# GpSimd's second scattered transfer waits for the first in a sequence's last four tiles

## The chip, the cores and the metric

The kernel runs on one core of a Trainium2 chip (trn2). The metric is the device time of one execution in microseconds (us). The engines are TensorE (PE in the rows, PEld for its weight loads), VectorE (DVE), ScalarE (ACT), GpSimd (POOL) and SyncE (SP), each with an instruction stream of its own. They wait for one another on semaphores. SP, ACT and POOL also issue DMA transfers.

## What is computed

One transformer layer over 4 sequences of 1024 tokens, 256 wide, in float32:

```
x = x + attention(layernorm(x))      # 16 heads, low-rank queries and keys, rotary part, causal
x = x + ffn(layernorm(x))            # softmax router over 16 experts, the best 2 of them, plus a shared expert
```

The router picks two experts for each token. Only those two expert results count for the token, weighted by their softmax values. The kernel therefore sorts the tokens by expert first: for each of its two experts a token's normalised row is written to that expert's list in HBM, and the expert stage reads the lists in blocks of 128 rows.

## The kernel before, in words

The 4096 tokens are 32 tiles of 128 tokens, 8 tiles to a sequence. The main part is a loop over sections t = 0 to 31. Section t works on several tiles at once: the attention of tile t, the input projections of tile n = t + 2, the output projection of tile p = t - 1, and the shared expert, the router and the lists of tile q = t - 2. Within a section TensorE goes through units of heads. A tile that stands later in its sequence sees more keys and has more units: the first tile of a sequence has 2, the last four have 16 each (`UNITS`). The order within a section is written out by hand: tables (`FIRST_TILE` to `LONG`, lines 87 to 97) say at which unit each side job falls due. In a sequence's last four tiles (`LONG`) the output projection of tile p falls due at unit 7 and the shared expert's `down` job of tile q at unit 10. After the last section the expert stage follows, and then the sum over the results.

GpSimd's part of a section (`section` in its block, lines 2145 to 2176) in a sequence's last four tiles, in the order of its instruction stream:

1. `out_lo(p, 1)` (line 2107): the low half of tile p's second attention output; SP then transposes `os_` to `oT`, which the output projection reads.
2. `rope(n)` (lines 2091 to 2103): the rotary part of tile n's queries and keys.
3. `picks(q)` (lines 2117 to 2120) and `hidden_lo(q)` (line 2111): the router's choice as a mask, and the low half of the shared expert's hidden values, which SP transposes to `hT` for `down`.
4. `norm(t + 4, p)` (lines 711 to 762): two layer norms; they wait for statistics of DVE, which come after the output projection of tile p.
5. `expert_rows(p)` (lines 2125 to 2128) and `out_lo(t, 0)` (line 2107).
6. `scatter(q)` (lines 2131 to 2141): it waits for `down(q)` and for the pair of two tiles ago, copies the places to `slot` (line 2137), and issues two indirect DMAs (line 2140) that write the tile's 128 rows of 1028 bytes to the list of each row's first expert and then to that of its second.
7. In some sections the weights of one to three experts are split into two halves (`split_expert`, lines 2066 to 2071): one in sections 14, 20 and 28, two in 15, 21, 22, 23 and 29, three in 30. In section 13 an all-reduce over the partitions (line 2173) stands here.

The first tile of the next sequence has another order: there `picks` and `hidden_lo` come before `out_lo(p, 1)` (line 2148).

A pair's two transfers count on one semaphore, `scattered[par]`, with par = q % 2; each adds 16 when it has landed. Those who wait on it are the scatter of tile q + 2, the norm that next writes the buffer `xs2[:, par]`, and at the end SP (lines 640 and 663), before it reads the lists.

Of the kernel before, what the change touches and what calls it, by code (L numbers as in the profile page):

```python
# [32 lines left out]
TB = S // P  # L33
# [3 lines left out]
E, I_E, TOPK = 16, 176, 2  # L37
# [26 lines left out]
def has(t):  # L64
    return 0 <= t < NT
# [32 lines left out]


OTHER_SCALES = 3  # L100


def places_in(t):
# [4 lines left out]
def due(name, tile, t, k, sub):  # L108

    if not has(tile):  # L110
        return False
    return (k, sub) == (None, None) if not has(t) else places_in(t)[name] == (k, sub)
# [24 lines left out]
def hi_count(name, n):  # L137

    return OPENING_HI.index((name, n)) + 1 if n < 2 else 3 * n + 1 + ("lat", "q0", "q1").index(name)
# [25 lines left out]
def build(nc, x, wqaT, wqb_peT, wqb_nopeT, wkva, wkT, wvT, wo, gateT, wgu, wd, wsg, wsd,  # L165
# [3 lines left out]
    with ctx:  # L169
# [3 lines left out]
        def sem(name):  # L173
            return ctx.enter_context(nc.semaphore(name))
# [119 lines left out]
        scattered = [sem(f"scattered{k}") for k in range(2)]  # L294
# [475 lines left out]
        def _(pe_):  # L770
# [73 lines left out]
            def side_bank(name, tile):  # L844

                if JOB[name, tile] > 0:
                    pe_.wait_ge(s.side_free, JOB[name, tile])
# [15 lines left out]
            def latent(n):  # L863
                if n == OTHER_SCALES:
                    side_bank("lat", n)
                    pe_.wait_ge(s.amax_ready, 1)
                    mm(f_ps[:, 2 * C:2 * C + 4], ones32[:, :], amax[:, A_O:A_R + 1], True, True)
                project(n, "lat", NQ, 2 * C)
# [603 lines left out]
        def _(dve):  # L1472
# [32 lines left out]
            def scales(cols, bound=None):  # L1505
                src = amax_all[:, cols] if bound is None else bound
                link(dve.tensor_scalar(amax_all[:, cols], src, 1e-30, None, ALU.max))
                link(dve.tensor_scalar(wamp[:, cols], amax_all[:, cols], 1.0 / (WMAX if bound is None else WBOUND), None, ALU.mult))
                link(dve.reciprocal(winv[:, cols], wamp[:, cols]))
# [68 lines left out]
            def other_scales():  # L1578
                dve.wait_ge(s.hi_q, hi_count("lat", OTHER_SCALES))
                scales(slice(A_O, A_R + 1), f_ps[:, 2 * C:2 * C + 4])  # L1580
                dve.tensor_scalar(f_out, wamp[:, A_KV:A_KV + 1], wamp[:, A_O:A_O + 1], f_root, ALU.mult, ALU.mult)
                dve.tensor_scalar(f_sgh, wamp[:, A_SG:A_SG + 1], 0.5, None, ALU.mult)
                link(dve.tensor_scalar(f_sd, wamp[:, A_SG:A_SG + 1], wamp[:, A_SG:A_SG + 1], 0.5 / HSCALE, ALU.mult, ALU.mult))
                link(dve.tensor_scalar(f_sd, f_sd, wamp[:, A_SD:A_SD + 1], None, ALU.mult))
                dve.sem_inc(s.scales, 1)
# [158 lines left out]
            def side(t, k=None, sub=None):  # L1744
                n, p, q = t + 2, t - 1, t - 2
                if due("lat", n, t, k, sub):
                    if n == OTHER_SCALES:
                        other_scales()
# [302 lines left out]
        def _(pool):  # L2051
# [79 lines left out]
            def scatter(q):  # L2131

                par = q % 2
                pool.wait_ge(s.side_free, JOB["down", q] + 1)
                if has(q - 2):
                    pool.wait_ge(scattered[par], 16 * TOPK * (q // 2))
                pool.tensor_copy(slot[:, par, :], slot_f[:, :]).then_inc(s.slot_done, 1)
                pool.wait_ge(s.slot_done, q + 1)
                for k in range(TOPK):
                    pool.indirect_dma_start(lists, bass.IndirectOffsetOnAxis(slot[:, par, k:k + 1], 0), xs2[:, par, k, :],  # L2140
                                            None).then_inc(scattered[par], 16)

# [2 lines left out]
            def section(t):  # L2145
# [22 lines left out]
                if has(q):  # L2168
                    scatter(q)
# [25 lines left out]
            norm(pool, NT + 4, NT - 1)  # L2195
            expert_rows(NT - 1)
            scatter(NT - 2)
            for n in range(5, 11):
                send(n, n)
            picks(NT - 1)  # L2200
            hidden_lo(NT - 1)
            for n in range(11, 15):
                send(n, n)
            scatter(NT - 1)
            for n in range(15, EARLY):
                send(n, n % XG)
# [54 lines left out]
```

## Time and profile before

| what | value |
|---|---|
| time, median of 3 runs | 1592.62 us (1591.97 to 1592.9) |
| the profiled execution | 1592.03 us, span 1589.2 us |
| PE busy | 1463.6 us (92% of the span) |
| DVE busy | 1210.4 us (76%) |
| ACT busy | 1009.7 us (64%) |
| POOL busy | 988.4 us (62%) |
| mean granted TensorE clock | 0.982 of full speed |

The span runs from the first to the last instruction of one execution that the hardware profiler took; the profiled execution's time holds a little more than its span. Busy time is the sum over an engine's instructions. The chain of waits is followed back from the last instruction, at each step to whatever released it; its shares say on which engines the end of the kernel depended. An engine's idle time in front of an instruction is put down to what ended it. For an indirect DMA on POOL the instruction and the transfer are two things in the rows: the instruction's row stands on POOL's timeline, the bytes in the DMA columns of a stretch.

### The profile page before, as it was taken

The numbers are of one execution on the slowest core, as the hardware profiler recorded it, in microseconds if no ns is written. First come the engines' busy times: TensorE is split into PE (matmuls) and PEld (weight loads), VectorE is DVE, ScalarE is ACT, GpSimd is POOL, SyncE is SP. The second block draws the span as 40 slices with busy tenths as digits, with TensorE's granted clock in tenths as the row PEclk, the third lists the DMA queues.
The fourth block names the chain that finished last, engine by engine and source line by source line (L and its number), as shares of the span: only waits on it lengthen the run. The fifth ranks groups of instructions, "written<-read, shape, count | busy, mean of one in ns | idle before, by whom it ended". The sixth has DMA issues, their size and how long they took to land.

```text
span 1589.2 us, 44790 instructions
## 1 busy us (share of the span) xinstructions
PE 1463.6 (92%) x16413; PEld 1082.6 (68%) x16414; DVE 1210.4 (76%) x2657; ACT 1009.7 (64%) x2399; POOL 988.4 (62%) x1567
## 2 busy tenths in 40 slices
PE   9879999998899999998999999989999999979990
PEld 3557777776667777776677777766777767657770
DVE  6877778987778887877777778877777788556666
ACT  3666667666567666765676667666666666547770
POOL 4477755452878556576878678758786582444450
PEclk9999999999999999999999999999999999989995
DMA  7456933313554331234543123254532311448518
GB/s 214 83 113 162 167 71 67 60 20 71 100 104 74 71 61 31 50 66 84 109 88 71 35 53 65 46 93 78 99 64 42 65 27 31 107 126 249 148 58 320
DMA packets 331075, 144.66 MB, mean 91 GB/s; under 512 B 278546, under 2 KB 321589, under 8 KB 330872
## 3 DMA queue, kind: packets, MB, share of 16 engines
q1 hardware_dynamic: 305296, 104.57, 33.0%
q10 hardware_dynamic: 18664, 20.52, 4.5%
q0 software_dynamic: 6912, 16.83, 3.5%
q8 instruction: 132, 2.16, 0.6%
q14 instruction: 71, 0.58, 0.1%
HBM read 47.04 MB, written 29.53 MB: 48 GB/s over the span
## 4 chain that ended last, share of the span: by engine, by line
PE 70%; DVE 9%; ACT 6%; DMA 5%; issue 4%; SPq 1%; another core or an unknown queue 1%; POOL 1%; ACTq 0%; DVEq 0%; POOLq 0%
PE of_ps L772 28%; PE s_ps L772 25%; PE t_ps L969 15%; DMA qT<-work 3%; DVE pT L1828 2%; ACT probs L1304 2%; ACT pT L1179 1%; ACT work L1182 1%; DVE smax L1801 1%; DVE weights L2037 1%; PE of_ps L1094 1%; PE t_ps L1080 1%; DMA work<-y_exp 1%; DVE work L1625 1%
## 5 line engine op out<-in xcount | busy, mean ns | idle before, releaser
L1828 DVE TENSOR_TENSOR pT<-t_ps,pT 128x512 f16<-128x512 f32 (+3 forms) x688 | 411.0, 598 | 146.6 <-ACT pT L1179 138.4
L1179 ACT CAST pT<-t_ps 128x512 f16<-128x512 f32 (+3 forms) x688 | 355.6, 517 | 239.3 <-PE t_ps L969 238.5
L772 PE MATMUL s_ps<-kT,qT 128*128 128x512 f16 (+3 forms) x2112 | 473.0, 336 | 4.0 <-DMA qT<-work 4.0
L969 PE MATMUL t_ps<-id,probs 128*128 128x128 f32 x2304 | 378.7, 279 | 22.3 <-ACT probs L1304 8.5
L969 PEld LDWEIGHTS t_ps<-id,probs 128*128 128x128 f32 x2304 | 256.9, 141 | 105.9 <-issue 46.4
L772 PEld LDWEIGHTS of_ps<-ckv,pT 128*128 128x128 f16 x6912 | 241.0, 98 | 41.3 <-DVE o_sb L1657 9.5
L772 PE MATMUL of_ps<-ckv,pT 128*128 128x64 f16 x6912 | 257.8, 193 | 7.1 <-DVE o_sb L1657 6.5
L772 PEld LDWEIGHTS s_ps<-kT,qT 128*128 128x128 f16 x2112 | 202.8, 98 | 72.7 <-DMA qT<-work 4.9
L1304 ACT ACTIVATE probs<-s_ps,nmax 128x640 f32<-128x640 f32 (+3 forms) x256 | 245.9, 961 | 0.1
L772 PE MATMUL of_ps<-weights,xT 128*128 128x128 f16 (+1 forms) x930 | 198.0, 349 | 19.0 <-DVE work L1625 8.6
L1790 DVE TENSOR_REDUCE nmax<-s_ps 128x1 f32<-128x640 f32 (+3 forms) x200 | 192.4, 962 | 17.4 <-PE s_ps L772 16.9
L1182 ACT ACTIVATE work<-of_ps,fac 128x512 f16<-128x512 f32 (+2 forms) x152 | 93.8, 617 | 114.4 <-PE of_ps L772 108.3
L2107 POOL TENSOR_TENSOR os_<-o_sb,os_ 128x512 f16<-128x512 f32 x60 | 70.3, 1171 | 151.1 <-ACT os_ L1179 142.5
L772 PEld LDWEIGHTS of_ps<-weights,xT 128*128 128x128 f16 x930 | 77.4, 98 | 94.5 <-DVE work L1625 11.1
L1309 ACT ACTIVATE probs<-s_ps,nmax 128x128 f32<-128x128 f32 (+3 forms) x256 | 135.4, 540 | 0.0
L2091 POOL TENSOR_TENSOR work<-work,sin_sb 128x544 f32<-128x544 f32 x60 | 96.1, 1601 | 34.3 <-ACT work L1182 20.5
L772 PE MATMUL s_ps<-maskbf,idbf 128*128 128x128 bf16 x512 | 112.4, 220 | 0.0
L1805 DVE TENSOR_REDUCE nmax<-s_ps 128x1 f32<-128x512 f32 (+2 forms) x160 | 95.2, 628 | 2.5 <-PE s_ps L772 2.2
L772 PE MATMUL of_ps<-weights,oT 128*128 128x256 f16 x768 | 89.1, 273 | 4.0 <-DVE work L1625 2.6
L772 PE MATMUL s_ps<-wgu_sb,pT 128*128 (+1 forms) x480 | 85.8, 315 | 0.4 <-ACT pT L1179 0.3
L1801 DVE TENSOR_REDUCE smax<-s_ps 128x1 f32<-128x512 f32 x128 | 82.5, 681 | 1.9 <-PE s_ps L772 1.9
L772 PEld LDWEIGHTS of_ps<-weights,oT 128*128 128x128 f16 x768 | 73.6, 98 | 14.3 <-DVE work L1625 3.0
(243 smaller groups left out, 2352.6 us busy)
## 6 DMA issues: line engine op xcount, KB each, us to landing
wgu_sb<-wgu ACTq DMA_DIRECT2D x8, 704.0 KB, 5.1
work<-lists SPq DMA_DIRECT2D x40, 128.5 KB
qT<-lists SPq DMA_DIRECT2D x40, 128.5 KB
x<-x SPq DMA_DIRECT2D x32, 128.0 KB
dense<-den SPq DMA_DIRECT2D x32, 128.0 KB
weights<-dense ACTq DMA_DIRECT2D x1, 4096.0 KB
qT<-y_exp SPq DMA_DIRECT2D x16, 256.0 KB, 6.4
work<-y_exp SPq DMA_DIRECT2D x16, 256.0 KB, 8.2
```

The source lines that it names most:

```text
L772: return pe_.matmul(o, a, b, start=start, stop=stop)
L969: last = pe_.transpose(t_ps[:, h, c * P:(c + 1) * P], probs[:, u % 2, g * L + j * P:g * L + (j + 1) * P], id32[:, :])
L1179: return act.copy(o, i)
L1182: return act.activation(o, i, ACT.Copy, scale=factor)
L1304: act.activation(probs[:, par, 0:L], s_flat[:, 1024 * par:1024 * par + L], ACT.Exp, bias=nmax[:, par, 0:1], accum_out=ssum[:, t % 2, u:u + ...
L1309: last = act.activation(probs[:, par, g * L:(g + 1) * L], s_flat[:, base:base + L], ACT.Exp, bias=nmax[:, par, g:g + 1], accum_out=ssum[:, ...
L1790: dve.tensor_reduce(nmax[:, par, 0:G], view, AX_X, ALU.max, negate=True).then_inc(s.max_ready, 1)
L1801: last = dve.tensor_reduce(smax[:, par, h:h + 1], bank[:, 0:(j1 - j0) * P], AX_X, ALU.max, negate=True)
L1805: last = dve.tensor_reduce(nmax[:, par, h * n:(h + 1) * n], view, AX_X, ALU.max, negate=True)
L1828: dve.tensor_tensor(pT[:, u % 2, 1, h, 0:w], t_ps[:, h, 0:w], pT[:, u % 2, 0, h, 0:w], ALU.subtract).then_inc(s.lo_p, 1)
L2091: st_.do(pool.tensor_tensor(rot2[:, :, k:ROPE:2], pe_of(n)[:, :, 1 - k:ROPE:2], sin_b, ALU.mult))
L2107: pool.tensor_tensor(os_[:, 1, :], o_sb[:, :], os_[:, 0, :], ALU.subtract).then_inc(s.lo_o, 1)
```

## The change

Before the second transfer of a pair, in the tiles q with q % 8 in 2, 3, 4, 5, GpSimd waits until the first transfer of that pair has landed. As q = t - 2, these scatters stand in the sections of a sequence's last four tiles: 16 of the 32 pairs. The count is 16 for each of the `TOPK` = 2 transfers of the q // 2 earlier pairs of this parity, plus 16 for the first of this pair.

```
+LONE = (2, 3, 4, 5)
...
                 pool.wait_ge(s.slot_done, q + 1)
                 for k in range(TOPK):
+                    if k > 0 and q % TB in LONE:
+
+                        pool.wait_ge(scattered[par], 16 * (TOPK * (q // 2) + k))
                     pool.indirect_dma_start(lists, bass.IndirectOffsetOnAxis(slot[:, par, k:k + 1], 0), xs2[:, par, k, :],
                                             None).then_inc(scattered[par], 16)
```

## Rows read from the trace of the kernel before

**Rows 1.** The page: busy time by engine; the chain that ended last, by engine.

```profile
PE 1463.6 (92%) x16413; PEld 1082.6 (68%) x16414; DVE 1210.4 (76%) x2657; ACT 1009.7 (64%) x2399; POOL 988.4 (62%) x1567
...
PE 70%; DVE 9%; ACT 6%; DMA 5%; issue 4%; SPq 1%; another core or an unknown queue 1%; POOL 1%; ACTq 0%; DVEq 0%; POOLq 0%
```

**Rows 2.** TensorE's waits: engine line waited for: us in total, times, longest.

```profile
PE of_ps L772 <- DMA x2T<-xs: 4.5, 2, 2.3
PE s_ps L772 <- DMA qT<-work: 4.0, 3, 2.0
```

**Rows 3.** The chain in order of time, section 6: start, us, what.

```profile
304.58 0.47 PE t_ps L969 x4
...
307.38 0.58 PE t_ps L969 x4
```

**Rows 4.** GpSimd's timeline, sections 6 and 31: start, us, instruction, idle before.

```profile
302.65 1.09 POOL L2140 DMA_INDIRECT lists<-xs,slot  x1 [0.29 <-POOL slot L2137]
304.05 0.98 POOL L2140 DMA_INDIRECT lists<-xs,slot  x1 [0.30 <-issue]
...
1339.57 0.97 POOL L2140 DMA_INDIRECT lists<-xs,slot  x1 [0.30 <-issue]
```

**Rows 5.** Stretches after section 6's pair: last columns are PEclk, DMA share, GB/s.

```profile
306.75:307.00 0.25, 0.25 (x15) 0.25 (x12) 0.25 (x2) 0.25 (x1) 0.00 (x0) 1.00 1.32 494
307.00:307.25 0.25, 0.25 (x14) 0.25 (x9) 0.25 (x1) 0.25 (x3) 0.00 (x0) 1.00 0.04 0
```

**Rows 6.** SyncE's waits: line waited for: us in total, times, longest.

```profile
SPq L489 <- DVEq L1928: 8.2, 1, 8.2
...
SPq L640 <- DMA lists<-xs,slot: 4.8, 1, 4.8
```

**Rows 7.** Line 640 alone: duration ns min/median/max, first and last start us.

```profile
L640 SPq EVENT_SEMAPHORE  x1: 17/17/17, 1342.4 to 1342.4; - x1
```

**Rows 8.** DMA issues: the last number is median us to landing.

```profile
qT<-work SPq DMA_TRANSPOSE x32, 7.8
```

**Rows 9.** GpSimd's timeline: where it next stands after pairs of several sections.

```profile
217.31 1.15 POOL L2107 TENSOR_TENSOR os_<-o_sb,os_ 128x512 f16<-128x512 f32 x1 [10.50 <-ACT os_ L1179]
...
876.93 1.16 POOL L2107 TENSOR_TENSOR os_<-o_sb,os_ 128x512 f16<-128x512 f32 x1 [3.62 <-ACT os_ L1179]
...
928.77 1.16 POOL L2107 TENSOR_TENSOR os_<-o_sb,os_ 128x512 f16<-128x512 f32 x1
...
945.28 0.85 POOL L2111 TENSOR_TENSOR hs<-hid,hs 128x352 f16<-128x352 f32 x1 [1.68 <-ACT hs L1179]
950.33 0.22 POOL L711 TENSOR_SCALAR ln_w<-ln_mv 128x2 f32<-128x2 f32 x1 [4.20 <-DVE ln_mv L1698]
...
981.03 1.16 POOL L2107 TENSOR_TENSOR os_<-o_sb,os_ 128x512 f16<-128x512 f32 x1 [1.02 <-ACT os_ L1179]
...
1037.50 0.19 POOL L2117 CAST ixf<-top_ix 128x2 f32<-128x2 uint32 x1 [0.42 <-DVE top_ix L1717]
...
1040.14 0.85 POOL L2111 TENSOR_TENSOR hs<-hid,hs 128x352 f16<-128x352 f32 x1 [1.28 <-ACT hs L1179]
1046.49 1.16 POOL L2107 TENSOR_TENSOR os_<-o_sb,os_ 128x512 f16<-128x512 f32 x1 [5.50 <-ACT os_ L1179]
...
1264.59 0.19 POOL L2117 CAST ixf<-top_ix 128x2 f32<-128x2 uint32 x1 [11.13 <-DVE top_ix L1717]
```

**Rows 10.** GpSimd's waits: line waited for: us in total, times, longest.

```profile
POOL amax_all L2173 <- DVEq L1601: 7.2, 1, 7.2
```

**Rows 11.** Tile oT in section 22: count: ns min/median/max, first and last start us.

```profile
L772 PE MATMUL of_ps<-weights,oT x24: 272/272/273, 946.0 to 948.5; 128*128 128x256 f16 x24
L548 SPq DMA_TRANSPOSE oT<-os_ x1: 1247/1247/1247, 930.0 to 930.0; - x1
```

**Rows 12.** Stretches where sequences two and three begin: the third number from last is PEclk.

```profile
412.00:415.00 3.00, 3.00 (x13) 2.03 (x12) 1.48 (x6) 1.14 (x2) 2.67 (x3) 0.50 0.72 187
...
741.00:744.00 3.00, 2.47 (x22) 1.74 (x23) 0.90 (x5) 1.08 (x2) 2.22 (x6) 1.00 0.82 167
```

More of the change, by code:

```diff
@@ L100 @@
 OTHER_SCALES = 3
+LONE = (2, 3, 4, 5)
 def places_in(t):
@@ L2139, in scatter @@
                 for k in range(TOPK):
+                    if k > 0 and q % TB in LONE:
+                        pool.wait_ge(scattered[par], 16 * (TOPK * (q // 2) + k))
                     pool.indirect_dma_start(lists, bass.IndirectOffsetOnAxis(slot[:, par, k:k + 1], 0), xs2[:, par, k, :],
```

## The prediction, made before the result

> **What bounds the kernel now.** I read the page first. TensorE is busy 92% of the span and holds 70% of the chain that ended last; GpSimd is busy 62% and holds 1% of that chain [rows 1]. The change touches GpSimd and the transfers it issues, so it can only cost time where a late GpSimd result or a shifted transfer becomes the last thing TensorE waits for. The second view is therefore the list of TensorE's waits. The only transfers in the attention sections for which it waited are the transposes of `x2T` and `qT`, 4.5 and 4.0 us in the whole span [rows 2]; no row there names `oT`, `hT`, the mask or the lists. The third view is the chain in order of time around one of the 16 pairs, that of section 6. While both transfers are under way TensorE goes from unit to unit in 307.38 - 304.58 = 2.80 us, and the chain runs through TensorE there [rows 3]. So there is nothing on the path beside the pair that the change could take away. Then I read GpSimd's own timeline for what stands behind the second transfer, which is the question that decides.
>
> **What the change adds: the length of one wait.** Now the second transfer of the pair is issued 304.05 - 302.65 = 1.40 us after the first, with 0.30 us between the instructions [rows 4]. The wait moves it to the landing of the first. No row of the trace gives that landing for a first transfer, so I bound it. Nearest row: at the end of the main part SP's line 640 waits 4.8 us for a pair and is let go at 1342.4 by the second transfer of section 31, which was issued at 1339.57 [rows 4, 6, 7]. That makes 2.83 us from issue to landing. With 0.29 us from a released wait to the DMA instruction, as it now stands in front of the first transfer, the second starts 2.83 + 0.29 - 1.40 = 1.7 us later than before. Lower end: the second can't start earlier than now, as it is still behind the first on GpSimd's stream, so the delay is not below 0. Next bound above: in section 6 the bytes of both transfers, and of other transfers beside them, had stopped by 307.00 to 307.25 [rows 5], 4.6 us after the first issue, which gives 4.6 + 0.29 - 1.40 = 3.5 us. Furthest bound: the slowest kind of transfer in the list with a landing time, the transpose of the queries, takes 7.8 us [rows 8], and that would give 6.7 us. I take 1.7 us, since its row is the same transfer on the same queue, and keep 0 and 6.7 for the range.
>
> The DMA instruction's own 0.98 us is thus not the transfer's time [rows 4]: bytes still flow 2 us after it has ended [rows 5]. The Trainium skill says the same (Perfetto Trace Analysis, "DMA Instruction — SWDGE (GPSIMD)": what the profiler shows ends with the last descriptor written). Whoever took 0.98 us for the landing would find the wait already over at the second issue, and a cost of 0 on GpSimd. The skill also has a price for a landing (DMA: Bandwidth & Descriptors, "Anatomy of one DMA — SWDGE (gpsimd) path": 2.0 us fixed and bytes / 436e3). For 128 x 1028 bytes that is an estimated 2.3 us, a delay of 1.2 us in the place of 1.7; this speaks against the change, as a fixed time that was shared by two transfers is then paid twice.
>
> **What the delay meets.** Sixteen pairs by 1.7 us are 27 us more of GpSimd's stream. Behind the waiting instruction stand the expert splits of some sections and then the next section's work; who waits for that are SP's transposes and, behind them, TensorE. Section by section:
>
> - Sections 4 to 7, 12, 13 and 31 have no expert to split. After the pair GpSimd idles until ACT or DVE gives it something: 10.50 us in section 4, which is among the shortest of these [rows 9], and 7.2 us in section 13, where it waits for DVE's expert maxima before the all-reduce [rows 10]. Any delay up to the furthest bound of 6.7 us disappears in this. In section 31 SP's line 640 is let go 1.7 us later, but the same SP stream then waits 8.2 us for the table [rows 6]. Cost 0.
> - Sections 14, 20 and 28 split one expert. The shortest idle time left is 3.62 us, in section 20 [rows 9]. That holds 1.7 and also 3.5 us. Cost 0.
> - Section 21 splits two, and the next `out_lo` at 928.77 follows without idle time, so it is 1.7 us late, and so is `rope` behind it. Then `hidden_lo` has 1.68 us of idle time and the norm 4.20 us [rows 9]: GpSimd is back on time after 5.88 us of cover. Meanwhile the late `out_lo` makes SP's transpose of `os_` start at 931.7 instead of 930.0. TensorE reads its result at 946.0 [rows 11], 16.0 us after the issue before. Even with the 7.8 us of the slowest transpose for landing, 8.2 us are spare. Cost 0.
> - Section 22 has 1.02 us of cover in front of `out_lo`; what is left, 0.7 us, meets the same waits. Section 23 ends a sequence: 0.42, 1.28 and 5.50 us of idle time follow one another, 7.2 us in sum [rows 9]; the mask comes 1.3 us late, the hidden values by 1.7 - 0.42 - 1.28, that is not at all. Section 15 ends in the same way. Cost 0.
> - Sections 29 and 30 hand `out_lo` on 1.7 us late. Then, as `rope` is no longer there for tiles beyond the last, GpSimd waits 11.13 us after section 29 [rows 9], and likewise after section 30. Cost 0.
>
> The moved transfers themselves come 1.7 us later and, alone, no slower. What reads the lists comes only after the table (above); the buffer `xs2` is written again a tile later. On SP nothing is queued behind the pair except through GpSimd's results. The sum is 0 us, at 1.7 us a pair and, by these covers, nearly so at 6.7: the profiled execution's 1592.03 us (span 1589.2 and 2.8 around it) stays. The median of the runs is 0.6 us above that execution, so I forecast 1592.6 us.
>
> **The rivals.**
>
> First, slower: the late `out_lo` reaches TensorE. The place is the three sections after which it follows without idle time, 21, 29 and 30; if the whole 1.7 us is passed on through `os_`, SP and the output projection, the price is 3 x 1.7 = 5.1 us and the time 1597.7 us. For it: GpSimd has no slack at that very point. Against it: the 16.0 us between transpose and use [rows 11]; it decides only from a lateness of about 8.2 us, beyond the furthest bound, and no wait of TensorE for `oT` is in its list now. Chance 0.07.
>
> Second, faster: with one scattered transfer at a time, other transfers land sooner. TensorE's waits for transfers in these sections come to 4.5 + 4.0 = 8.5 us in all [rows 2]; half of that gone gives 1588.4 us. For it: the pair shares the DMA engines with the transposes. Against it: units do not lengthen beside a pair [rows 3], and only half of the pairs change. Chance 0.05.
>
> Third, the granted clock. Where sequence two begins, TensorE runs at 0.50, the 1.2 GHz level, for the 3.0 us from 412 to 415 after the gaps of the sequence's first tile; where sequence three begins it stays at 1.00 [rows 12]. If a shift of a few tenths of a microsecond takes the one stretch away or adds another, the time moves by 1.5 us, half of 3.0: 1591.1 or 1594.1 us. For it: the two beginnings have nearly the same work and differ in the clock. Against it: the change should shift nothing on TensorE. Chance 0.10.
>
> Fourth, the change doesn't do what it says, because the first transfer has landed when the second is due. It would need a landing within 1.40 us, against 2.83 us seen. Time 1592.6 us as well, chance 0.02.
>
> **How the numbers follow.** My own case has 0.76. A time within 0.2% of before, 3.2 us to either side and about what a measurement of this kernel can tell from no change, comes out of it and of the third and fourth rival: 0.76 + 0.10 + 0.02 = 0.88. Faster has 0.05 and slower 0.07. The range is the forecast with one clock stretch more or less (1.5 us), and the spread of the three runs beyond it, 0.6 below and 0.3 above: 1590.5 to 1594.4 us. It leaves out the first two rivals.
>
> **What would show it.** In the changed profile the second `lists` DMA of section 6 should start 1.7 us (at most 3.5) later than 1.40 us after the first, its idle time put down to the DMA, while a pair that the change leaves alone keeps its 1.4. GpSimd's idle time in front of `out_lo` after section 4 should shrink from 10.50 to about 8.8 us, after section 22 from 1.02 to 0, and `L711` in section 22 should still wait for DVE. TensorE's list should have no new row for `oT` or `hT`. The forecast is wrong if such a row appears, if the first lands later than 8 us after its issue, or if the units beside a pair get shorter or longer.

## The result and the profile after

The changed kernel takes 1582.27 us (median of 4 runs, 1580.78 to 1584.01) where the kernel before, timed beside it, takes 1592.3 us (1589.81 to 1592.9). The ratio is 0.9926, with a 95% interval of 0.9909 to 0.9943: faster by 0.74%, some 10 us below the forecast and outside its range. The profiled execution of the changed kernel took 1584.01 us with a span of 1581.3 us, 7.9 us less than the span before.

The page of the changed kernel, busy time by engine, answers to [rows 1]. No engine has noticeably less to do (ScalarE 0.3 us less, the others a little more); TensorE's share rises mainly because the span is shorter.

```profile
PE 1465.5 (93%) x16413; PEld 1084.5 (69%) x16414; DVE 1214.1 (77%) x2657; ACT 1009.4 (64%) x2399; POOL 988.5 (63%) x1567
```

So waiting went away. Whose it was stands in the list of TensorE's waits, the view of [rows 2]. First the kernel before, with the row that I had passed over (engine, tile, line, what it waited for: us in total, times, longest):

```profile
PE t_ps L969 <- ACT probs L1304: 8.5, 11, 1.3
```

Then the changed kernel. Its lines are one higher.

```profile
PE of_ps L773 <- DMA x2T<-xs: 4.5, 2, 2.3
PE s_ps L773 <- DMA qT<-work: 3.8, 3, 2.0
...
PE t_ps L970 <- ACT probs L1305: 0.4, 1, 0.4
```

The waits for transfers are what they were. The waits of the transposes for ScalarE's exponentials of line 1304 (1305 in the changed kernel), 11 of them, are gone but for one. Each of the 11 stands 3.6 to 4.9 us behind the start of the first DMA instruction of one of the 16 pairs. What happens there shows in section 7. The kernel before, timeline (start, us, engine, line, operation, count, idle time before it and what ended it):

```profile
359.99 0.86 PE L772 MATMUL of_ps<-ckv,pT 128*128 128x64 f16 x24
...
360.12 1.09 POOL L2140 DMA_INDIRECT lists<-xs,slot  x1 [0.29 <-POOL slot L2137]
...
360.69 0.64 PE L969 MATMUL t_ps<-id,probs 128*128 128x128 f32 x4
...
361.51 0.98 POOL L2140 DMA_INDIRECT lists<-xs,slot  x1 [0.30 <-issue]
...
361.90 0.63 PE L969 MATMUL t_ps<-id,probs 128*128 128x128 f32 x4
...
363.04 0.59 ACT L1179 CAST pT<-t_ps 128x512 f16<-128x512 f32 x1 [2.42 <-PE t_ps L969]
...
364.79 0.66 PE L969 MATMUL t_ps<-id,probs 128*128 128x128 f32 x4 [0.85 <-ACT probs L1304]
```

The changed kernel in the same place:

```profile
360.38 0.86 PE L773 MATMUL of_ps<-ckv,pT 128*128 128x64 f16 x24
...
360.51 1.09 POOL L2144 DMA_INDIRECT lists<-xs,slot  x1 [0.29 <-POOL slot L2138]
...
362.05 0.59 ACT L1180 CAST pT<-t_ps 128x512 f16<-128x512 f32 x1 [1.03 <-PE t_ps L970]
...
362.30 0.63 PE L970 MATMUL t_ps<-id,probs 128*128 128x128 f32 x4
...
364.16 0.64 PE L970 MATMUL t_ps<-id,probs 128*128 128x128 f32 x4
364.17 0.98 POOL L2144 DMA_INDIRECT lists<-xs,slot  x1 [2.56 <-DMA lists<-xs,slot]
```

In each unit TensorE transposes the probabilities (`t_ps<-id,probs`), ScalarE casts the result (`pT<-t_ps`), and TensorE multiplies it with the latent values (`of_ps<-ckv,pT`, the values group). Read the rows from the values group, which ends while the pair's first DMA instruction runs. Before, ScalarE's next cast sits idle for 2.42 us although the transposes that it reads began at 360.69, and TensorE's transposes then stand 364.79 - 361.90 = 2.89 us apart. After, the cast's idle time is 1.03 us and the distance 364.16 - 362.30 = 1.86 us. That is 1.03 us in one section.

What the cast waited for is in the trace's semaphore events. ScalarE's `prob_hi` (its waits stand in lines 1324 and 1326) waits for the signal of an older values group (`pv_made`) and then for that of the transposes (`p_made`). The values signal normally comes 0.21 us after the start of the group's last matmul. Counting as late a signal that comes more than 0.25 us after that, 19 of the 344 values signals of the kernel before are late, by 17.6 us in sum, and each of the 19 was expected between 0.29 and 1.39 us after the start of one of GpSimd's two DMA instructions. The longest, 1.35 to 1.54 us, were caught by the first instruction or between the two and stayed held into or through the second. In section 7 the signal was expected at 360.87, 0.75 us into the first, and came at 362.22; the transposes' signal behind it came at 362.96, just before the cast. In the changed kernel 17 are late, by 8.9 us in sum, and the longest by 0.97 us. One values signal of it has no record, in section 7, 0.17 us behind the start of the second instruction; the transposes' signal behind that one came 0.66 us late, so the count lacks a hold.

Summed over the 16 pairs, TensorE's instructions move up by 9.8 us (after against before, each taken 10 us behind the first instruction of the pair against 0.5 us ahead of it): 1.47 us in section 15, 1.35 in section 20, but 0.07 in section 6. The rest of the span gives 2.0 us of this back: 1.4 us are lost ahead of the first of these pairs, where the two kernels do the same, and 1.1 us in a half-clock stretch where sequence three begins, which had none before [rows 12]; 0.5 us come back elsewhere. The stretches of the changed kernel where sequences two and three begin (the third number from last is PEclk):

```profile
411.50:414.50 3.00, 3.00 (x14) 1.95 (x13) 1.58 (x6) 1.14 (x2) 2.67 (x3) 0.50 0.72 196
739.50:742.00 2.50, 2.50 (x11) 1.74 (x10) 1.27 (x6) 1.14 (x2) 2.17 (x3) 0.50 0.86 193
```

### The profile page after: what moved, and what is told of

Its sections match the earlier page's. It is cut to its first block, busy times and chain, and to the rows that moved or that the text cites. A ratio compares the mean times of both kernels' runs of the same rounds, so it can differ in the third digit from the quotient of the medians.

```text
span 1581.3 us, 44790 instructions
## 1 busy us (share of the span) xinstructions
PE 1465.5 (93%) x16413; PEld 1084.5 (69%) x16414; DVE 1214.1 (77%) x2657; ACT 1009.4 (64%) x2399; POOL 988.5 (63%) x1567
## 3 DMA queue, kind: packets, MB, share of 16 engines
q8 instruction: 132, 2.16, 0.6%
## 4 chain that ended last, share of the span: by engine, by line
PE 71%; DVE 9%; ACT 6%; DMA 4%; issue 4%; SPq 1%; another core or an unknown queue 1%; POOL 1%; ACTq 0%; DVEq 0%; POOLq 0%
PE of_ps L773 29%; PE s_ps L773 25%; PE t_ps L970 15%; DMA qT<-work 3%; DVE pT L1829 2%; ACT pT L1180 1%; ACT work L1183 1%; DVE smax L1802 1%; ACT probs L1305 1%; PE of_ps L1095 1%; DVE weights L2038 1%; PE t_ps L1081 1%; ACT probs L1310 1%; DMA work<-y_exp 1%; DVE work L1626 1%
## 5 line engine op out<-in xcount | busy, mean ns | idle before, releaser
L2144 POOL DMA_INDIRECT lists<-xs,slot x64 | 67.0, 1047 | 62.1 <-DMA lists<-xs,slot 47.7
```

## Experiments

Theory A: while GpSimd issues an indirect transfer, the signal that a values group of TensorE is done is held; two instructions 1.4 us apart hold it through both, and it is the distance between them that helps, not the landing. Theory B: two scattered transfers under way together slow something down, and only the landing wait helps. Theory C: nothing but phase and clock.

| kernel | ratio to before (95%) | late values signals near an issue: count, us | TensorE's wait for `probs`, us | TensorE's shift at the 16 pairs, us |
|---|---|---|---|---|
| before | 1 | 19, 17.6 | 8.5 | 0 |
| the change | 0.9926 (0.9909 to 0.9943) | 17, 8.9 | 0.4 | -9.8 |
| e1, a gap only | 0.9931 (0.9913 to 0.9949) | 14, 9.1 | 0.7 | -9.5 |
| e2, pair behind values | 0.9975 (0.9962 to 0.9988) | 17, 18.3 | 6.1 | -2.9 |
| e3, each behind values | 0.9914 (0.9896 to 0.9933) | 3, 0.9 | no row | -12.0 |
| e4, each ahead of values | 0.9942 (0.9924 to 0.9959) | 24, 14.2 | 1.1 | -9.0 |
| e5, pair ahead of values | 1.0026 (1.0012 to 1.0040) | 22, 25.1 | 15.2 | +6.7 |
| e6, the other tiles | 1.0068 (1.0055 to 1.0081) | 18, 14.6 | 5.8 | -3.4 |
| e7, the change again | 0.9945 (0.9933 to 0.9958) | 14, 7.4 | 0.3 | -10.4 |
| e8, e3 again | 0.9941 (0.9928 to 0.9954) | 2, 0.6 | no row | -12.0 |
| e9, other number | 1.0001 (0.9987 to 1.0015) | 19, 19.4 | 9.9 | +1.7 |
| e10, numbers exchanged | 1.0008 (0.9995 to 1.0021) | 19, 19.5 | 10.0 | +1.5 |
| e11, told by a transpose | 1.0006 (0.9993 to 1.0020) | see e11 | 6.3 | -2.9 |

The ratio is timed; the other three columns come from one profiled execution each. In eight of them a values signal that falls due near an issue has no record and isn't counted (four in e7, one each in the change, e4, e5, e6, e8, e10 and e11). The kernels e1 to e4, e5 to e8, e9 with e10, and e11 were each timed on one chip beside the kernel before, whose median was 1594.33, 1593.03, 1594.46 and 1590.07 us.

**e1: a gap without the landing.**

```
                     for k in range(TOPK):
+                    if k > 0 and q % TB in LONE:
+                        pool.tensor_scalar(xn[:, :], cos_sb[:, :, :].rearrange("p t r -> p (t r)")[:, 0:D], 1.0, None, ALU.add)
                     pool.indirect_dma_start(lists, ...
```

> No landing wait. In the same 16 tiles GpSimd does one operation on a scratch tile between the two transfers (expected near 1.3 us, as its other 128x256 float32 operations), so the second instruction starts about 3.0 us after the first, while the first has landed in hardly any pair. Theory A (TensorE's completion signals are held while GpSimd issues an indirect transfer, and two issues 1.4 us apart hold them through both; the landing is irrelevant): most of the gain, 5 to 11 us faster than before, best guess 8. Theory B (two scattered transfers under way together slow something down; only the landing wait helps): 0 to 3.5 us faster. Theory C (the gain is a matter of phase or clock): no sign foretold, within 2 us of before.

The scratch operation was shorter than expected, so the second instruction started 2.19 to 2.36 us after the first, 0.8 us later than before. That is ahead of the first one's landing in every pair (the changed kernel never resumed within 3.1 us of the first issue). Faster by 0.69%, as much as the change. The landing wait isn't needed; Theory B, which gave at most 3.5 us, falls, and so does Theory C, which gave 2.

**e2: the pair back to back, behind a values group.** `scatter_unit(q)` is the unit whose values signal was held in the kernel before.

```
+LONE = {2: 12, 3: 12, 4: 11, 5: 10}
+LAST = {26: 11, 27: 10, 28: 10, 29: 10}
+def scatter_unit(q):
+    return unit_of(q + 2, LAST.get(q, LONE.get(q % TB)))
...
+                    if k == 0 and q % TB in LONE:
+                        pool.wait_ge(s.pv_made, scatter_unit(q) + 1)
```

> The pair stays back to back (1.4 us apart, both in flight together as before), but in the same 16 tiles the first instruction waits for TensorE's signal that the values group of one unit is done, so that both issues fall between two values groups. Theory A: the first issue holds nothing, the second can reach the next values group at its end: 6 us faster (4 to 9), with that group's signal late by 0 to 0.9 us in place of 0.6 to 1.5 us. Theory B: both transfers overlap as before, so no gain, within 1 us of before. Theory C: within 2 us of before.

Faster by 0.25%, 4.0 us, at the lower end of what Theory A expected and outside Theory B's 1 us. The held signals were later than I had thought, 0.85 to 1.52 us, since the next values group ended beside the second instruction or just as the first gave way to it. The gain is that of sections 7, 15 and 23 (4.5 us), where a hold through both instructions became one through the second alone; the others together lost 1.6 us.

**e3: each instruction behind a values group.**

```
+                    if q % TB in LONE:
+                        pool.wait_ge(s.pv_made, scatter_unit(q) + k + 1)
```

> As the one before, but the second instruction waits for the values group of the next unit as well, so the two issues stand 2 to 3 us apart, each just behind a values signal; no landing wait. Theory A: nearly every late values signal in the 16 sections goes, also the single ones of 0.3 to 0.7 us that the changed kernel still has: 10 to 16 us faster than before, so faster than the changed kernel. Theory B: the second starts before the first has landed in most pairs, 0 to 3.5 us faster. Theory C: within 2 us of before.

The late signals go, 17.6 us of them down to 0.9, and the wait for `probs` has no row any more. Faster by 0.86%. Section 7 in the profile of e3, timeline:

```profile
359.65 1.09 POOL L2148 DMA_INDIRECT lists<-xs,slot  x1 [1.84 <-PE of_ps L778]
...
361.07 0.86 PE L778 MATMUL of_ps<-ckv,pT 128*128 128x64 f16 x24
...
362.22 0.98 POOL L2148 DMA_INDIRECT lists<-xs,slot  x1 [1.48 <-PE of_ps L778]
```

The two stand 2.57 us apart, one on either side of a values group, and neither covers its end at 361.93.

**e4: each instruction ahead of the end of a values group, with the landing wait.**

```
+                    if q % TB in LONE:
+                        if k > 0:
+                            pool.wait_ge(scattered[par], 16 * (TOPK * (q // 2) + k))
+                        pool.wait_ge(s.lo_p, 2 * (scatter_unit(q) + 2 * k) + 2)
```

> The landing wait of the change is kept, and each of the two instructions further waits for VectorE's signal that lets TensorE start a values group, so that each issue starts about 0.6 us before that group's end. Theory A: in each pair both issues hold a values signal by 0.5 to 0.8 us, in sum about as much as the pair held before: the gain of the change goes, 4 us faster to 6 us slower than before. Theory B: the two transfers never overlap, so the gain stays, 8 to 12 us faster than before. Theory C: no sign foretold.

A miss for Theory A as I had it. 24 signals were held, 14.2 us in sum, yet 0.58% of gain stayed. No single hold is longer than 0.95 us, and TensorE waits for `probs` 1.1 us in all. Against e3, 13.3 us more of lateness cost 3.0 us at the pairs. So a hold by one instruction is mostly covered by what ScalarE and TensorE have in hand. What costs time, as far as these runs tell, is a pair 1.4 us apart, where the hold goes on into the second instruction or the second holds the next signal as well.

**e5: the pair back to back, ahead of the end of a values group.**

```
+                    if k == 0 and q % TB in LONE:
+                        pool.wait_ge(s.lo_p, 2 * scatter_unit(q) + 2)
```

> The opposite of the pair behind a values group: in the same 16 tiles the pair is back to back, without a landing wait, and its first instruction waits for VectorE's signal that lets TensorE start a values group, so that the group ends about 0.5 to 1 us after the first issue began. Theory A: all 16 signals of those groups are held until the end of the second issue, 1.6 to 2.3 us late each (before: 0.6 to 1.5 us), and the loss grows: 13 us slower than before (6 to 20). Theory B: the two transfers overlap as they did before, so no change, within 1.5 us of before. Theory C: within 2 us of before.

Slower by 0.26%, 4.1 us: the sign of Theory A, and less than its 6 to 20 us, since most signals were let out after 0.8 to 1.9 us and not at the end of the second instruction. TensorE's wait for `probs` nearly doubles, to 15.2 us:

```profile
PE t_ps L975 <- ACT probs L1310: 15.2, 15, 1.8
```

With the same two instructions, the same transfers and the same 1.4 us between them, the loss can be made larger (e5) or smaller (e2) by placing the pair against the values groups. Theory B allowed 1.5 us at most, and both intervals stay clear of that; they reach down to 1.9 us, so against C's 2 us it is e1 and e3 that decide.

**e6: the landing wait in the other 16 tiles.** `LONE = (0, 1, 6, 7)` in the changed kernel.

> The landing wait of the change, but in the other half of the tiles (q % 8 in 0, 1, 6, 7), not in the 16 of the change. Theory A: in those sections no values group of TensorE ends inside both issues (two are late by 0.3 us in the trace of before), so nothing is gained: within 2 us of before. Theory B: those pairs overlap in the same way, so some gain, 5 to 10 us faster. Theory C: no sign foretold.

Both theories missed: slower by 0.68%, 10.8 us. The loss is another one, and it is the prediction's first rival in other sections. The waits of TensorE in e6:

```profile
PE of_ps L773 <- DMA hT<-hs: 8.0, 4, 2.7
...
PE of_ps L773 <- DMA oT<-os_: 2.7, 1, 2.7
```

Neither row exists before or after. In a sequence's shorter first tiles GpSimd has not the idle time to absorb the wait: `hidden_lo` and `out_lo` come late, SP's transposes too, and TensorE stands for `hT`, 8.0 us in four times, and once for `oT`, 2.7 us. Behind such a stand it ran at half clock, as in the sections at 1094 and 1129 us (third number from last):

```profile
1094.00:1096.00 2.00, 2.00 (x10) 1.51 (x11) 0.00 (x0) 0.00 (x0) 1.42 (x8) 0.50 0.00 0
1129.00:1131.00 2.00, 2.00 (x20) 1.56 (x19) 0.40 (x3) 0.00 (x0) 1.42 (x7) 0.50 0.49 90
```

The held signals of the 16 sections stay, 5.8 us of waits for `probs`, less than 8.5 because the pairs of some sections (20 above all) fell otherwise against the values groups.

**e7 and e8: the change and e3 side by side.**

> The changed kernel once more, beside the next one on the same chip: 8 to 12 us faster than before by either theory.

> Each of the two instructions behind a values signal, once more, to be held against the changed kernel on the same chip. Theory A: 2 to 3 us faster than the changed kernel, 10 to 15 us faster than before, as the single holds of up to 0.6 to 0.97 us that are left there cost little. Theory B: 0 to 3.5 us faster than before.

1584.13 us (1581.74 to 1588.24) and 1582.26 us (1580.89 to 1585.9). The profiles have e8 1.6 us ahead at the pairs; the times can't tell the two apart. Both beat the kernel before, and no version was found that certainly beats the change.

**e9 and e10: is it the semaphore's number?** In e9 `pv_made` is allocated last, in e10 it changes places with `p_made` in the list of names.

> The kernel before, with the semaphore of the values groups allocated last, so that it has another number (190 in place of 143); nothing else is changed. This asks why it is the signal of the values groups that is held. If it is held because of what that group is: about 19 late values signals, 17 to 18 us in sum, and the time of before within 3 us. If it is held because of its semaphore's number: no late values signals near GpSimd's issues and 8 to 14 us faster, or other semaphores held in its place.

> The kernel before, with the numbers of two semaphores of TensorE exchanged: that of the values groups and that of the transposes. If the hold goes with the group: the values signals are late as in before, those of the transposes on time, and the time of before within 3 us. If it goes with the number: signals of transposes that fall due 0.2 to 1.4 us behind the start of an issue are late, those of values on time; the time between 14 us faster and 6 us slower.

The hold goes with the values group: 19 late signals in each, at the same pairs, and no difference in time that the intervals show.

**e11: another instruction gives the signal.**

```
+def told_by_turn(t, u):
+    return t % TB >= 4 and 9 <= u <= 13
...
+                    if c == 0 and h == 0 and told_by_turn(t, u - 2):
+                        last.then_inc(s.pv_made, 1)
...
-                last.then_inc(s.pv_made, 1)
+                if not told_by_turn(t, u):
+                    last.then_inc(s.pv_made, 1)
```

> GpSimd as in the kernel before. For the units 9 to 13 of a sequence's last four tiles the values group signals nothing itself: the first transpose that follows two units later in TensorE's order, the next instruction after the group's end and its side work, counts the same semaphore up, about 0.4 us later at most. This asks what is held, the group's own signal or everything behind the group. If only the signal that the values' matmul itself sends is held: no signal is late near GpSimd's issues in those sections, the long stalls of ScalarE and TensorE go, 5 to 12 us faster than before. If the end of the group is held: the transposes' signals are late by as much as the values signals were, and the time is that of before within 3 us, or up to 6 us slower, since the signal comes later everywhere.

The first transpose behind a values group normally counts 0.32 us after its start; at all 16 pairs it took 0.72 to 2.16 us. So the hold isn't bound to the instruction that signals: what comes behind the group is held as well. The time is that of before. Section 7 of e11 shows the cast waiting as before:

```profile
360.01 0.63 PE L973 MATMUL t_ps<-id,probs 128*128 128x128 f32 x4
...
360.83 0.98 POOL L2147 DMA_INDIRECT lists<-xs,slot  x1 [0.31 <-issue]
...
362.29 0.58 ACT L1186 CAST pT<-t_ps 128x512 f16<-128x512 f32 x1 [2.34 <-PE t_ps L973]
```

## Why the prediction was wrong

**The step that failed** is in the first part: "there is nothing on the path beside the pair that the change could take away". It was read from one pair, that of section 6 [rows 3]. There a unit does take 2.80 us, and the change gains only 0.07 us there, the least of the 14 pairs at which it gains; in section 15 it gains 1.47 us. One look at section 7, 15 or 20 would have shown a cast idle for 2.0 to 2.7 us beside the pair. What the runs showed in place of "nothing" is a wait on the path at most of the pairs: the values signal is held while GpSimd issues, ScalarE's cast comes late, and TensorE waits. Over the 16 pairs the change gives back 9.8 us of that, and a gap without any landing wait 9.5 us (e1). Of the prediction's own signs of being wrong the last one came true: units beside a pair got shorter. The second view had a sign as well: TensorE's wait for `probs`, 8.5 us, was third in its list, and I took only the rows of transfers from it [rows 2], because the change is about a transfer. (The list does have a row that names the lists, 0.8 us, but for their reading in the expert stage; nothing hangs on it.) The same step made me give "faster" 0.05, with "units do not lengthen beside a pair" as the reason against.

**The length of the wait** was undersized. The second instruction starts 3.40 to 5.47 us after the first, 4.1 in the mean, where 1.40 + 1.7 = 3.1 was forecast; the mean delay is 2.7 us, inside the bounds of 0 and 6.7. The landing that I took came from the pair of section 31, when the main part was ending; there the changed kernel needs 4.0 us, and in section 6, where SP's stores and transposes run beside it, 4.93. The Trainium skill's price for such a transfer (DMA: Bandwidth & Descriptors, "Anatomy of one DMA — SWDGE (gpsimd) path") gave an estimated 2.3 us. The trace does not agree: GpSimd resumed 3.1 to 5.2 us after the issue.

**The cover** was right, with one place open. GpSimd now idles 47.7 us in front of the second instruction, in 16 waits, where it had idled 0.3 us each time, and no new row of TensorE's waits shows a cost of it:

```profile
L2144 POOL DMA_INDIRECT lists<-xs,slot x64 | 67.0, 1047 | 62.1 <-DMA lists<-xs,slot 47.7 <-POOL slot L2138 9.6 <-issue 4.9
```

The idle time of `out_lo` after section 4 falls from 10.50 [rows 9] to 7.23 us:

```profile
218.14 1.15 POOL L2108 TENSOR_TENSOR os_<-o_sb,os_ 128x512 f16<-128x512 f32 x1 [7.23 <-ACT os_ L1180]
```

No row of TensorE names `oT` or `hT`. (In the repeat, e7, one does, 0.5 us for `hT`; but so does one in e9, e10 and e11, 0.5 to 1.0 us, where nothing waits for a landing.) The open place is section 14: in the change and in e7 TensorE loses 0.7 to 0.8 us there, most of it in two waits for VectorE's `pT` 9 to 12 us behind the pair, which neither the kernel before nor e3 has. Whether the later expert split behind the pair causes them isn't shown. SP's wait for the lists grows from 4.8 [rows 6] to 6.9 us and stays off the path.

**The rivals.** The slower one did not come, in these 16 tiles; e6 shows it real where the cover is short. The faster one had the right sign and the wrong mechanism: it expected shorter waits for transfers, which went from 8.5 to 8.3 us. The clock rival happened against the gain: at the stretch at 739.5 us TensorE falls back by 1.1 us, where 1.5 was forecast. That the first had landed already is refuted by the 16 waits.

## What to carry to other kernels

When a change touches two neighbouring instructions, compare all their places in the trace, not one: a steady rhythm beside one pair says nothing of the other 15. Read the whole list of the bounding engine's waits, and follow each row to the signal that ended it, also where the row names another engine than the change. Where GpSimd issues two indirect transfers back to back beside a dense stream of matmuls, some other work between the two, or a wait that places each behind a group's signal, can be worth more than the time it takes on GpSimd, where GpSimd has the idle time (the landing wait cost 10.8 us in the tiles that had not, e6).

## What the runs showed of the hardware

- TensorE's signal of a values group (15 to 24 matmuls of 64 columns in these sections, each with a weight load) that falls due 0.3 to 1.4 us after GpSimd starts an indirect DMA instruction of 1.0 to 1.1 us comes late. In the kernel before 11 of the 19 came 1.3 to 1.8 us after that start, thus 0.2 to 0.8 us after the instruction had ended; two, in sections 9 and 17, came at 0.6 us, while it still ran, and six later. If a second instruction starts 1.40 us after the first, the hold can go on into it; in section 7 the values signal then got out 0.7 us into the second and the transposes' signal 1.45 us. Of the signals that fell due 0.2 to 1.1 us behind a start, 16 of 16 were late in the kernel before, 17 of 17 in the changed one and 23 of 25 in e4.
- The signals of transposes and scores that fall due there are mostly on time, unless a values signal is held ahead of them; then they come out behind it. Of the 39 in the kernel before that fall due 0.2 to 1.1 us behind a start and don't follow a held values signal (up to 1.5 us after it came), 32 are on time, two are 0.4 us late (behind the side jobs of the next point) and five have no record.
- But values signals aren't the only ones that are held. In sections 9 and 17 the signal of a side job's group (`of_ps<-weights,xT`), due 0.12 us behind the second start, came 0.55 us late, although the held values signal ahead of it had been out 0.9 us before it was due. ScalarE waited for it; the kernel before, section 9:

```profile
436.15 1.46 PE L772 MATMUL of_ps<-weights,xT 128*128 128x512 f16 x6
...
437.43 0.98 POOL L2140 DMA_INDIRECT lists<-xs,slot  x1 [0.30 <-issue]
...
438.14 0.69 ACT L1182 ACTIVATE work<-of_ps,fac 128x512 f32<-128x512 f32 x1 [0.48 <-PE of_ps L772]
```

In sections 11, 19 and 27 two scores signals fell due around the second start, and the one record that there is stands 0.6 us after the second of them was due, with no values signal held ahead. In e11 transposes' signals were late with no values signal to be held.
- In section 7 the signal that is held falls due 0.75 us into the first instruction, before that has ended and before the second has begun; spacing the issues by 0.8 us without any wait for the data removes the loss (e1). So it is the issuing that holds, not the landing. What in the issuing does it, and why nearly every values signal that falls due there is held and few of the others are, stays open; the number of the semaphore (e9, e10) and the signalling instruction (e11) are ruled out as the cause.
